# A two-layer decoder with routed experts: GpSimd's drained steps in halves, routings moved, and the last logits in another bank

### What is the reference?

```python
x = LN(x + causal_attention_16_heads(x))          # layer 0
x = LN(x + cosine(x @ Wv.T + bv, ctx @ Wt.T + bt))
x = LN_gb(x + ffn0(x))     # 8 experts, top 2 one after the other: the second reads x + 0.5 * first
x = LN(x + causal_attention_16_heads(x))          # layer 1
x = LN(x + cross_attention_16_heads(x, ctx))
x = LN(x + ffn1(x))        # 16 experts, top 3 mixed by their normalised gates
# each expert: relu(x @ W1 + b1) @ W2 + b2, hidden width 256
```

### Which lines change?

GpSimd's attention steps yield twice a step rather than once, and in layer 0's drain a half step goes ahead of each scatter. The logits of the last layer are formed one quarter later, in `bank[6]` rather than in the values' banks, for steps below 48; ScalarE copies them in the first quarter of the next step. The wait of the value products for that copy goes, and the turn of the next input waits for it instead. Three routings and the combination of the first group move to earlier tiles or quarters.

```diff
@@ -566,7 +566,7 @@
                     pe.wait_ge(p.v_parts, 2 * i + 2)
                     need(pe, p.o_raw, i - 1)
-                    if p.tail.now(i):
+                    if p is first and p.tail.now(i):
                         pe.wait_ge(p.tail.kept, p.tail.done(i))
@@ -601,6 +601,8 @@
                                 pe.wait_ge(p.x, i + 2 - B)
                             need(pe, p.v, i + 1)
+                            if p is later and p.tail.now(i - 1):
+                                pe.wait_ge(p.tail.kept, p.tail.done(i - 1))
                             nc.tensor.transpose(bank[6][:, 384:512], batch(b), ident[:]).then_inc(p.turned, 1)
@@ -621,8 +623,10 @@
                     if g == 0 and p is first:
                         cosine_item_pe(pe, gates0, i, par)
-                    if g == 2:
-                        (cosine_pe if p is first else logits_pe)(pe, p, i, par)
+                    if g == 2 and p is first:
+                        cosine_pe(pe, p, i, par)
+                    if g >= 2 and p is later:
+                        logits_pe(pe, p, i, g)
                     if g == 0 and live(p, i - 2):
@@ -656,8 +660,10 @@
                     if g == 1 and p is first:
                         cosine_item_act(act, gates0, i, par)
-                    if g == 3:
-                        (cosine_act if p is first else logits_act)(act, p, i, par)
+                    if g == 3 and p is first:
+                        cosine_act(act, p, i, par)
+                    if g in (0, 3) and p is later:
+                        logits_act(act, p, i, g)
                     if g == 0 and live(p, i + 1):
@@ -811,6 +817,7 @@
                     ins.then_inc(p.v_parts, 1)
                 beside(i, 1)
+                yield i, 0
                 if p is first:
@@ -819,7 +826,7 @@
 
                 beside(i, 2)
-                yield i
+                yield i, 1
 
@@ -1002,33 +1009,41 @@
         LOGGED = 2 * B + SPLIT_1[0][1] + 4
 
-        def logits_pe(pe, p, i, par):
+        def logits_at(p, i):
+
+            if i < p.n:
+                return 3, bank[6][:, 384:512], bank[6][:, 0:E1]
+            return 2, tail_bank(p, i)[:, 0:128], tail_bank(p, i)[:, 128:LK]
+
+        def logits_pe(pe, p, i, g):
 
             c = p.tail
-            if not c.now(i):
+            when, turned, logits = logits_at(p, i)
+            if not c.now(i) or g != when:
                 return
-            into = tail_bank(p, i)
-            if i == LOGGED + 1:
-                pe.wait_ge(routes1[0].found, 1)
             need(pe, c.kept, c.done(i - 1))
+            if i < p.n:
+                pe.wait_ge(p.v, min(i + 2, p.n))
             if c.has(i, 4):
-                last = nc.tensor.matmul(into[:, 128:LK], turned_1[:, i - 4 - c.lo, 0:128], gate_w1, start=True, stop=True)
+                last = nc.tensor.matmul(logits, turned_1[:, i - 4 - c.lo, 0:128], gate_w1, start=True, stop=True)
             if c.has(i, 3):
                 pe.wait_ge(p.x, i - 2)
-                last = nc.tensor.transpose(into[:, 0:128], batch(i - 3 - c.lo), ident)
+                last = nc.tensor.transpose(turned, batch(i - 3 - c.lo), ident)
             last.then_inc(c.turned, 1)
 
-        def logits_act(act, p, i, par):
+        def logits_act(act, p, i, g):
 
             c = p.tail
-            if not c.now(i):
+            if g == 0:
+                i -= 1
+            if not c.now(i) or (g == 0) != (i < p.n):
                 return
+            _, turned, logits = logits_at(p, i)
             act.wait_ge(c.turned, c.done(i))
-            made = tail_bank(p, i)
             if c.has(i, 4):
-                ins = nc.scalar.activation(logits_1[:, i - 4 - c.lo, :], made[:, 128:LK], ACT.Copy)
+                ins = nc.scalar.activation(logits_1[:, i - 4 - c.lo, :], logits, ACT.Copy)
             if c.has(i, 3):
-                ins = nc.scalar.activation(turned_1[:, i - 3 - c.lo, 0:128], made[:, 0:128], ACT.Copy)
+                ins = nc.scalar.activation(turned_1[:, i - 3 - c.lo, 0:128], turned, ACT.Copy)
             ins.then_inc(c.kept, 1)
@@ -1609,7 +1624,7 @@
         logged0 = [(gates0.read, r.lo + r.nb) for r in routes0]
         logged1 = [(gates1.kept, gates1.done(2 * B + r.lo + r.nb + 3)) for r in routes1]
-        stats_at = {(14, 3): (1, 0), (16, 2): (1, 1), (18, 1): (2, 0), (20, 1): (2, 1), (20, 3): (3, 0),
+        stats_at = {(15, 0): (1, 0), (16, 2): (1, 1), (18, 1): (2, 0), (20, 1): (2, 1), (20, 3): (3, 0),
                     (22, 1): (3, 1), (23, 1): (4, 0), (25, 1): (4, 1)}
@@ -1664,13 +1679,15 @@
                 if (i, g) == (LOGGED + 1, 0):
                     prefix_pe(pe, routes1[0], bank[4 + (LOGGED + 1) % 2])
+                if (i, g) == (LOGGED + 1, 2):
+                    pe.wait_ge(routes1[0].found, 1)
 
...
                 if t == 1:
                     pe.wait_ge(gates1.kept, gates1.done(X1))
-                if t == 11:
+                if t == 9:
                     pe.wait_ge(later.y, X1)
@@ -1703,8 +1720,10 @@
                     soft_act(act, routes0[1])
                     peaks_act(act, routes0[1])
-                if t == r1B.starts_at + 9:
+                if t == r1B.starts_at + 6:
                     inner0_act(act, fusing, groups[0])
+                if t == r1B.starts_at + 14:
+                    outer0_act(act, fusing, groups[0])
 
@@ -1721,13 +1740,12 @@
                 if t == 9:
                     soft_act(act, routes1[1])
-                if t == 11:
+                if t == 10:
                     peaks_act(act, routes1[1])
...
             until(attention, (X0, 1))
             tiles_act(act, moe0, beside_tiles0)
-            outer0_act(act, fusing, groups[0])
             attention = attention_act(act, later, beside1)
@@ -1767,10 +1785,11 @@
                     nc.vector.tensor_copy(earlier[:], earlier_f)
                     chain["picks"] = picks_dve(dve, routes0[0], rank0, logged0[0])
-                if i == 14 and g in (1, 2):
+                if i == 14 and g in (0, 1):
                     go("picks", 6)
-                if (i, g) == (15, 0):
+                if (i, g) == (14, 3):
                     chain["slots"] = route0_dve(dve, routes0[0], bank[6])
+                    go("slots", 5)
                 if i == 15:
@@ -1782,9 +1801,9 @@
                     chain["slots"] = route0_dve(dve, routes0[1], bank[7])
                     go("slots", 20)
-                if t == r1B.starts_at + 5:
+                if t == r1B.starts_at + 3:
                     stats0_dve(dve, fusing, groups[0], 0)
-                if t == r1B.starts_at + 12:
+                if t == r1B.starts_at + 10:
                     stats0_dve(dve, fusing, groups[0], 1)
@@ -1797,20 +1816,23 @@
                 if (i, g) == (LOGGED + 1, 0):
                     chain["slots"] = route1_dve(dve, routes1[0], bank[4 + (LOGGED + 1) % 2])
-                if i == LOGGED + 1:
-                    go("slots", 5)
+                if i == LOGGED + 1 and g < 2:
+                    go("slots", (5, 4)[g])
+                if (i, g) == (X1, 0):
+                    go("slots", 20)
 
...
                 if t == 8:
                     chain["picks"] = picks_dve(dve, routes1[1], rank1, logged1[1])
-                if 8 <= t < 11:
-                    go("picks", 6)
-                if t == 11:
+                if t == 8:
+                    go("picks", 20)
+                if t == 9:
                     chain["slots"] = route1_dve(dve, routes1[1], bank[7])
-                if 11 <= t < 15:
-                    go("slots", 5)
+                    go("slots", 9)
+                if 10 <= t < 14:
+                    go("slots", 3)
 
@@ -1850,7 +1872,7 @@
                 if t == 0:
                     some(attention, 2)
-                if t % 2 == 1 and t <= 11:
+                if t <= 13:
                     some(attention, 1)
@@ -1863,10 +1885,10 @@
 
             def beside1(i, late):
-                if (i, late) == (14, 2):
-                    spread0_pool(pool, fusing, groups[1], 0)
                 if (i, late) == (15, 0):
                     fetch0_pool(pool, groups[2], r1B)
+                if (i, late) == (15, 1):
+                    spread0_pool(pool, fusing, groups[1], 0)
                 if (i, late) == (15, 2):
@@ -1891,16 +1913,15 @@
 
             attention = attention_pool(pool, first, beside0)
-            until(attention, X0 - 1)
+            until(attention, (X0 - 1, 1))
             back_pool(pool, moe0, r0A, beside_backs)
...
             send_pool(pool, routes0[1], [(0, b) for b in range(routes0[1].nb)])
             back_pool(pool, moe0, r0B, nothing)
-            for group in groups[0:2]:
-                fetch0_pool(pool, group, r1A)
-                if group.i == 0:
-                    beta0_pool(pool, fusing, group)
+            fetch0_pool(pool, groups[0], r1A)
+            beta0_pool(pool, fusing, groups[0])
             sum0_pool(pool, fusing, groups[0])
```

(1 more changed line is left out.)

### What does the profiler show before the change?

How to read it: one execution, slowest core, us unless ns; L and a number is a source line. 1 busy time by engine, 2 the same in 40 slices (tenths; PEclk the granted TensorE clock), 3 DMA queues, 4 the chain that set the end, 5 groups by cost and what they waited for, 6 DMA issues and landing times.

```text
span 852.2 us, 16125 instructions
## 1 busy us (share of the span) xinstructions
PE 691.3 (81%) x4188; PEld 537.6 (63%) x4188; DVE 601.7 (71%) x1671; ACT 572.6 (67%) x2374; POOL 344.0 (40%) x609
## 2 busy tenths in 40 slices
PE   4999999997876957998899999899968788599300
PEld 2667777665665856676666777666756577499300
DVE  3687888887555536687888989988898765244463
ACT  2898878875333535797899999999858744366200
POOL 1123323335365376845532222222217607554383
PEclk9999999999686979999999999999998998799755
DMA  3596000000113443600000000000001214345221
GB/s 100 204 365 200 1 2 1 2 1 23 45 63 110 127 135 94 273 1 2 2 1 2 1 2 1 2 1 2 2 1 35 68 51 123 110 132 147 61 67 40
DMA packets 44417, 55.32 MB, mean 65 GB/s; under 512 B 4068, under 2 KB 39780, under 8 KB 43688
## 3 DMA queue, kind: packets, MB, share of 16 engines
q1 hardware_dynamic: 38104, 40.16, 14.9%
q0 software_dynamic: 5792, 13.41, 5.0%
q10 hardware_dynamic: 432, 0.73, 0.3%
HBM read 38.00 MB, written 28.41 MB: 78 GB/s over the span
## 4 chain that ended last, share of the span: by engine, by line
PE 41%; DVE 15%; POOL 14%; ACT 12%; issue 10%; DMA 4%; DVEq 2%; ACTq 0%; POOLq 0%; SPq 0%
PE bank L553 10%; ACT probs L685 7%; PE bank L579 6%; PE bank L1260 5%; PE bank L560 5%; PE bank L1268 5%; POOL slot_x L1217 5%; DVE neg_max L716 3%; POOL once L1543 3%; ACT probsT_hi L655 2%; POOL slot_b L1368 2%; PE bank L551 2%; PE bank L1252 2%; DVE probsT_lo L722 1%; DVE qg L748 1%
## 5 line engine op out<-in xcount | busy, mean ns | idle before, releaser
L685 ACT ACTIVATE probs<-bank,neg_max 128x128 f32<-128x128 f32 x768 | 272.8, 371 | 64.7 <-DVE neg_max L716 61.5
L553 PE MATMUL bank<-kj,qg 128*128 128x512 f32 x384 | 200.0, 603 | 0.0
L716 DVE TENSOR_REDUCE neg_max<-bank 128x4 f32<-128x512 f32 x192 | 131.8, 687 | 51.5 <-PE bank L553 45.2
L685 ACT ACTIVATION_READ_ACCUMULATOR probs<-bank,neg_max 128x1 f32 x768 | 160.4, 209 | 0.0
L722 DVE TENSOR_TENSOR probsT_lo<-bank,probsT_hi 128x512 fp32r<-128x512 f32 x192 | 131.4, 684 | 17.4 <-ACT probsT_hi L655 16.2
L805 POOL TENSOR_TENSOR v_pad<-v_f,zero_row 128x64 fp32r<-128x64 f32 x96 | 30.4, 338 | 265.7 <-DVE v_f L757 265.7
L579 PE MATMUL bank<-probsT_hi,v_pad 128*128 128x256 f32 x384 | 110.8, 370 | 25.0 <-ACT once L1031 17.5
L1310 ACT ACTIVATE hidT<-bank,wq_buf 128x128 f32<-128x128 f32 x276 | 86.3, 365 | 58.3 <-PE bank L1260 58.0
L560 PE MATMUL bank<-front,probs 128*128 128x128 f32 x768 | 118.9, 278 | 7.6 <-ACT probs L685 6.7
L655 ACT ACTIVATE probsT_hi<-bank 128x512 fp32r<-128x512 f32 x192 | 117.7, 613 | 5.4 <-PE bank L560 5.4
L579 PEld LDWEIGHTS bank<-probsT_hi,v_pad 128*128 128x128 f32 x384 | 63.4, 195 | 68.9 <-issue 40.4
(11 more groups left out here) (204 smaller groups left out, 1167.9 us busy)
## 6 DMA issues: line engine op xcount, KB each, us to landing
slot_x<-in_zeros SPq DMA_DIRECT2D x2, 2816.0 KB, 40.4
pack<-in_pack SPq DMA_DIRECT2D x1, 5136.0 KB, 17.6
xq<-slot_x SPq DMA_DIRECT2D x19, 256.0 KB
slot_y<-eo SPq DMA_DIRECT2D x19, 256.0 KB
pack<-in_pack SPq DMA_DIRECT2D x1, 2568.0 KB, 19.7
slot_x<-in_empty SPq DMA_DIRECT2D x2, 1056.0 KB, 27.4
xq<-slot_x SPq DMA_DIRECT2D x7, 264.0 KB, 3.2
xq<-slot_b SPq DMA_DIRECT2D x7, 256.0 KB, 3.5
```

The lines of the kernel that those rows point to most:

```text
L553: nc.tensor.matmul(bank[slot(g, 2)][:], qg[:, par, g, :], kj[:, par].rearrange("p a b -> p (a b)"), start=not layer.causal, stop=True).the ...
L685: ins = nc.scalar.activation(probs[:, g, j, :], bank[slot(g, 2)][:, j * 128:(j + 1) * 128], ACT.Exp, bias=neg_max[:, g, j:j + 1], accum_ou ...
L716: nc.vector.reduce_max(neg_max[:, g, :], sc, AX, negate=True).then_inc(p.max, 1)
```

### What were the times without the change?

| what | value |
|---|---|
| median of 3 runs | 858.82 us (855.97 to 860.26) |
| the profiled execution: its own time / span of its trace | 854.37 / 852.2 us |
| mean granted TensorE clock, share of full | 0.921 |
| PE busy | 691.3 us (81%) |
| DVE busy | 601.7 us (71%) |
| ACT busy | 572.6 us (67%) |
| POOL busy | 344.0 us (40%) |

### Did it help?

The edit cost 1.0% of the run time.

The changed kernel is slower: 865.61 us median (863.52 to 870.36), against 859.54 us (855.97 to 860.61) for the kernel before, a ratio of 1.0101 with a 95% interval of 1.0074 to 1.0129. The forecast was 846 us. The profiled execution took 863.52 us; its span is 861.6 us, 9.4 us longer than the 852.2 us of before.

A forecast was written before the change was run, and what follows sets the result against it. No engine was taken to bound the whole kernel; the change acts on waits between engines. Gains of 4 + 3 + 3.5 + 1 + 1 = 12.5 us from 858.8 gave 846.3, predicted as 846 us, 837 to 858 eight times in ten.

The forecast's parts named there:

- the stall would move: Cross-attention: the value products' wait for ScalarE's logits copy lifts, but the next input's turn waits for it instead; 1 us gain.
- the strongest way to a slower kernel: Cross-attention: copy, turn and input copy in one quarter, 1 us more in 13 steps, about 866 us; slower overall: chance 0.13.
- The start of layer 1: End of first expert stage: three gathers leave the first group's way, its statistics come two tiles earlier; 3 us gain.
- The queue of scatters: After the first expert stage's first routed pass: half steps shrink GpSimd's queue by up to 8 us; 4 us counted.
- The last stage: Last expert stage: picks and slots in one go start the second part's sends about three tiles earlier; 3.5 us gain.
- The sends of the first routing: First routing for the last expert stage: sends move up a quarter of a step, much of it hidden; 1 us gain.

### Why was the prediction wrong?

The forecast was 12.5 us less; the measurement is 1.0% more, about 9 us in the profiled executions.

**The main cause.** In the cross-attention ScalarE's copy of the turned input and logits was moved a quarter later, into the next step, and TensorE's turn of the next input waits for it. A step grew from 9.80 to 10.65 us, the eight steps of one stretch by 6.5 us, and TensorE's waits for that copy in them from 7.1 to 13.5 us. With the copy alone moved ahead of the fourth quarter's exponentials, in the same bank and with the same waits, a step took 9.28 us and the kernel 853.87 us, a ratio of 0.9982 (0.9960 to 1.0003) to the kernel before instead of 1.0101 (1.0074 to 1.0129).

**The step of the prediction that failed there.** It said that the turn would wait for the same copy, "one quarter later and behind an exponential of the same length", and so that the stall would move, worth 1 us. The chain was mis-sized. In ScalarE's program the later place lies behind two blocks of four exponentials, each with a copy of transposed probabilities, and the two copies of `o_raw`, the raw attention results (0.24 and 0.38 us), between them. From the end of the scores to the turn it takes 5.8 us, where the old chain, with one block, took 3.1 us. TensorE has about 4.1 us of matmuls of its own in that time and idles 1.65 us a step, instead of 0.87.

The prediction did name this link as the strongest way to a slower kernel: ScalarE's copy, TensorE's turn and ScalarE's copy of the turned input, all in one quarter, at 1 us more in each of 13 steps. The size per step is nearly right (0.85 us), and its chance was put too low. The mechanism is another: for the turn itself ScalarE idled only 0.48 us a step, and the length lies in what stands ahead of the copy. That its price of 866 us meets the measured 865.61 us is luck, as it is made of 13 us of this link and half of the forecast gain, and the runs showed 6.5 us over the eight steps here, the rest of the loss elsewhere.

What the Trainium skill states of the engines bears on this: in "Trainium Architecture — The Big Picture", section "Inside one NeuronCore", each engine runs its own instruction stream and they meet only at semaphores. This trace agrees: two copies of 0.07 and 0.18 us held TensorE for 1.65 us because of what stood ahead of them in ScalarE's stream.

**The start of layer 1: 3 us less forecast, 5.0 us more measured.** The prediction saw three gathers leave the way of the first group, and overlooked that the spread of the second group (the shift and factor by which ScalarE normalises it) had gone behind the three gathers of the third. These wait for the last stores of the expert stage (4.85 us), and ScalarE stood 9.3 us waiting for the spread. With the spread alone put back ahead of them, the stretch took 6.1 us instead of 10.8.

The tiles of the pass ahead of it also took 3.4 us more, 28.3 instead of 24.9 us. The three gathers had left the way of the first group's sum, but they now stand between that sum and its spread. ScalarE, which normalises the first group three tiles earlier, waited 1.25 us for the spread, and TensorE 2.84 us for the hidden activations behind it in ScalarE's program. All six kernels with these moves have such a wait, of 2.8 to 3.3 us, and 27.2 to 28.6 us for these tiles; in the kernel before, and with only GpSimd's half steps added to it, no such wait reaches 0.5 us and the tiles take 24.9 and 24.6 us. The moves of the gathers, the statistics and the normalisation were not tried one by one, so which of them does it is not shown. The earlier statistics did not bring an earlier start.

**The queue of scatters: 4 us forecast.** The prediction saw GpSimd send results of the first pass until 258.19 us that "were ready at about 249", and so a queue of up to 8 us. That reading was wrong; VectorE wrote the last result only at 256.56 us, 1.9 us ahead of the last scatter (258.50):

```profile
255.95 0.29 DVE L1336 TENSOR_TENSOR eo_rows<-bank,pack 128x128 f32<-128x128 f32 x1 [0.68 <-DMA slot_b<-eo_rows,xq]
256.27 0.29 DVE L1339 SCALAR_TENSOR_TENSOR eo_rows<-eo_rows,xq 128x128 f32<-128x128 f32 x1
```

The bracket says that GpSimd did hold it back: a result waits until a scatter has landed and one of the four result buffers is free. The last four results waited 1.4 us for that in all. By an estimate from these rows the queue was thus worth about 3.3 us, 1.9 behind the last result and 1.4 ahead of it, and not 8. GpSimd's half steps alone, added to the kernel before, brought 0.17% (0.01 to 0.33), about 1.5 us. The changed kernel did gain 6.1 us up to its last pass in the profiled execution; what the earlier first routing did of this, and what was chance, was not separated.

**The last stage: 3.5 and 1 us forecast, none measured.** The sends of its second routing started 27.2 us after the stage's first quad instead of 26.6. From the first pick to the first send it is indeed 1.9 us shorter (10.7 instead of 12.6 us), but the eight tiles before it took 16.5 instead of 14.0 us, at a granted TensorE clock of 0.79 instead of 1.00. The sends of the first routing were to give 1 us; the three steps around that routing took 2.2 us less, and the stretch from there to the first quad 2.0 us more.

**Both causes together.** With the logits' place and the spread undone in one kernel, and all else as changed, the time was 853.64 us, a ratio of 0.9965 (0.9943 to 0.9988). So the two new orders hold the whole loss, and the rest of the change is worth a few tenths of a per cent. The copy ahead of the exponentials and the spread ahead of the gathers were not run in one kernel.

### What carries over to other kernels?

Before an operation is moved along an in-order engine, write down all that stands ahead of it at the new place, up to the result that it hangs on, and compare that length with the work that the waiting engine has in the same time; a wait taken from one product and given to another is a gain only if the chain behind it gets no longer. Keep on the same engine what somebody waits for ahead of what waits for a DMA. A busy queue behind a burst of results does not say how much the queue costs: look up when the last result was written, and what it had waited for.

### What did the runs show of the hardware?

TensorE's granted clock differs in the stages with gaps. The turn of a quad of four takes 0.60 to 0.66 us in some rows and 1.03 to 1.13 us in others, the two levels of 2.4 and 1.2 GHz; in the changed kernel the first turn after a wait of 8.4 us took 1.11 us, and a turn 10.7 us later 0.60 us:

```profile
306.56 1.11 PE L1267 MATMUL bank<-front,xq 128*128 128x128 f32 x4 [8.43 <-DMA xq<-slot_b]
...
317.24 0.60 PE L1267 MATMUL bank<-front,xq 128*128 128x128 f32 x4
```

Over the last pass's tiles of the first expert stage, the kernel before and then the changed kernel (window, its length, then busy time and instructions of TensorE, its weight load, VectorE, ScalarE and GpSimd, then granted clock, DMA share, GB/s):

```profile
312.62:337.51 24.89, 21.75 (x145) 19.28 (x145) 14.64 (x44) 14.92 (x44) 18.02 (x23) 0.89 0.31 86
306.56:334.83 28.27, 23.34 (x145) 21.52 (x145) 11.34 (x47) 15.02 (x44) 18.62 (x24) 0.79 0.24 70
```

For the same 145 matmul records TensorE was busy 21.75 us at a granted clock of 0.89 in the kernel before, and 23.34 us at 0.79 in the changed one. Of the 3.4 us more, 1.6 us are thus longer busy time and 1.8 us idle time. The Trainium skill's page "TensorE: Matmul & The Clock Gate", section "Part 1: The HAM clock gate", tells of these two states, slow when TensorE has been idle; the trace agrees, with 1.11 us for the turn after the wait of 8.4 us and 0.60 us for the later one.

The first expert stage did not repeat from run to run. Six of the profiled kernels, the changed one and those made from it, have the same code up to its second pass: the first quad of that pass was turned at 257.0 to 257.2 us in three of them and at 260.8 to 262.2 us in the three others. From 203 to 230 us the changed kernel had a granted clock of 0.86, the kernel with the two orders put back 0.68. A gain of a few us in that stage cannot be read from one profile.
